# Query scores between the halves of the key scores, and two transfers issued earlier in a two-attention kernel

## The diff under test

Three edits. (1) On TensorE the first piece of a key tile is issued, then the query scores of the turn, then the remaining pieces of the key tile. (2) The store of the reciprocals to DRAM is issued at the start of its step, ahead of the load of the next head, of the context store and of the mask rows; in the phases of attention B VectorE takes the reciprocals one turn earlier. (3) In the last step of a phase the load of the next phase's first head is issued ahead of the mask rows (`qs<-mrows`), in all phases but the first.

```diff
 (SyncE, for k in range(STEPS[kind]))
+                    if kind != "T" and k == SPREAD_AT.get(kind):
+                        spread_reciprocals(kind, r, b)
                     if k < UP - 1 and kind != "T":
                         load_unit(kind, r, k + 1, b)
...
-                    if k == SPREAD_AT.get(kind):
+                    if kind == "T" and k == SPREAD_AT[kind]:
                         spread_reciprocals(kind, r, b)
+                    if k == UP - 1 and kind not in ("A0", "BE", "T"):
+                        load_unit(kind, r, UP, b)
                     if kind_at(kind, k, 1):
                         sp.wait_ge(mrow_sb, u)
...
-                    if k == UP - 1 and kind not in ("BE", "T"):
+                    if k == UP - 1 and kind == "A0":
                         load_unit(kind, r, UP, b)
 (VectorE)
-                        if NORMS.per[kind] and (k, i) == ((2, 7) if kind == "T" else (SPREAD_AT[kind], 0)):
+                        if NORMS.per[kind] and (k, i) == ((2, 7) if kind in ("BL", "BE", "T") else (SPREAD_AT[kind], 0)):
 (TensorE, for i in range(TURNS[kind]))
+                        rest = []
                         if j is not None:
-                            q, ky = qs[(k - 2) % RING], ks[(k - 2) % RING]
                             if i == 0:
                                 pe.wait_ge(mrow_in[(k - 2) % RING], 16 * (2 * ph + (k - 2) // RING + 1))
-                            for n, (lo, hi) in enumerate(pieces(which, j)):
-                                ...
-                                last.then_inc(s2_ready, 1)
+                            score_piece(kind, r, k, j, 0)
+                            rest = range(1, len(pieces(which, j)))
                         if kind != "T":
...
                             last.then_inc(s1_ready, 1)
+
+                        for n in rest:
+                            score_piece(kind, r, k, j, n)
```

More of the change, by code:

```diff
@@ L1140, in last_node @@
                     last.then_inc(fin_ps, 1)
+            def score_piece(kind, r, k, j, n):
+                which = kind_at(kind, k, 2)
+                q, ky = qs[(k - 2) % RING], ks[(k - 2) % RING]
+                lo, hi = pieces(which, j)[n]
+                x0 = piece_no(kind, k, j) + n
+                bank = s2[x0 % 2]
+                need(pe, exp_done, PIECES.before(kind, r) + x0 - 1)
+                for t, at, q0 in key_tiles(which, j):
+                    first, end = max(lo, at), min(hi, at + S - q0)
+                    if first >= end:
+                        continue
+                    diagonal = which == "A" and first == at
+                    last = mm_strips(bank[:, first - lo:end - lo], ky[0:KALL, t * 128:(t + 1) * 128],
+                                     q[0:KALL, q0 + first - at:q0 + end - at], stop=not diagonal)
+                    if diagonal:
+                        last = mm_strips(bank[:, at - lo:at - lo + 128], ident_h[:, :], mask_k[:, :],
+                                         start=False)
+                last.then_inc(s2_ready, 1)
             def phase(kind, r, c, b):
```

## The program it belongs to

```python
xn = layernorm(x)                                   # x: 2 x 1024 x 128
# attention A: 16 heads of 8, rotary embedding, causal
q, k, v = heads(xn @ qkv_w.T + qkv_b)
q, k = rope(q), rope(k)
s = where(causal, -max, q @ k.T / sqrt(8))
a = (softmax(s) @ v) @ out_w.T + out_b
# attention B: 6 nodes one after the other, 8 heads of 16, no mask
for c in range(6):                                  # nodes[-1] = xn
    q = ew[c,0] * (nodes[c-1] @ We[eq] + be[eq])
    k = ew[c,1] * (nodes[in_k] @ We[ek] + be[ek])
    v = ew[c,2] * (nodes[in_v] @ We[ev] + be[ev])
    nodes[c] = act_w[c] * mha(q, k, v, Wq[c], Wk[c], Wv[c], Wo[c]) + q
return x + a + layernorm(nodes[5])
```

## The kernel as it stood

| | us |
|---|---|
| median of 3 runs (1528.2 to 1532.68) | 1531.91 |
| the profiled execution's own time | 1524.57 |
| its span | 1522.8 |
| TensorE matmul busy | 1457.8 (96%) |
| VectorE busy | 1183.5 (78%) |
| of it the maxima, 1024 instructions, 1106 ns each in the mean | 1119.5 |
| ScalarE busy | 1113.5 (73%) |
| of it the exponentials, 1792 instructions, 600 ns each | 976.3 |
| ScalarE idle put down to TensorE's scores, ahead of the exponentials | 292.8 |
| VectorE idle put down to TensorE's scores, ahead of the maxima | 248.3 |
| TensorE idle put down to loads of keys, attention B / A | 9.5 / 5.6 |

### Profiler output for the unedited kernel

How to read it: one execution, slowest core, us unless ns; L and a number is a source line. 1 busy time by engine, 2 the same in 40 slices (tenths; PEclk the granted TensorE clock), 3 DMA queues, 4 the chain that set the end, 5 groups by cost and what they waited for, 6 DMA issues and landing times.

```text
span 1522.8 us, 62514 instructions
## 1 busy us (share of the span) xinstructions
PE 1457.8 (96%) x27498; PEld 736.3 (48%) x27498; DVE 1183.5 (78%) x1207; ACT 1113.5 (73%) x2219; POOL 445.3 (29%) x930
## 2 busy tenths in 40 slices
PE   6999999999999999999999999999999999999994
PEld 4567777644444444444444444444444444445431
DVE  7778777797878868788787787886877878878772
ACT  3377777677877877778777887887777877777681
POOL 5321114334322333133322332233323332230110
PEclk9899999999999999999999999999999999999996
DMA  7131112343232322323223223132232322321202
GB/s 242 47 110 48 48 54 89 110 137 113 94 99 73 119 91 72 97 100 101 96 78 98 100 87 106 65 124 91 72 95 100 106 93 75 104 94 58 66 30 58
DMA packets 116080, 138.53 MB, mean 91 GB/s; under 512 B 14945, under 2 KB 90466, under 8 KB 115682
## 3 DMA queue, kind: packets, MB, share of 16 engines
q1 hardware_dynamic: 115810, 134.54, 27.2%
HBM read 65.04 MB, written 62.39 MB: 84 GB/s over the span
## 4 chain that ended last, share of the span: by engine, by line
PE 82%; DMA 6%; ACT 4%; DVE 3%; issue 2%; SPq 2%; POOL 1%; ACTq 0%; DVEq 0%; POOLq 0%
PE s L959 51%; PE cps L1054 23%; PE misc L959 7%; DMA ks<-dram_qk_b 4%; ACT probs L740 3%; SPq L418 1%; DMA ks<-dram_qk_a 1%; SPq L495 1%; PE misc L954 1%; DVE neg_max L916 1%; DMA qs<-mrows 0%; DMA dram_raw_b<-csb 0%; DMA ctx_b<-dram_raw_b 0%; DVE fin L823 0%; POOL parts L564 0%
## 5 line engine op out<-in xcount | busy, mean ns | idle before, releaser
L916 DVE TENSOR_REDUCE neg_max<-s 128x1 f32<-128x1024 f32 (+7 forms) x1024 | 1119.5, 1106 | 298.5 <-PE s L959 248.3
L740 ACT ACTIVATE probs<-s 128x512 f32<-128x512 f32 x1792 | 976.3, 600 | 298.0 <-PE s L959 292.8
L959 PE MATMUL s<-qs,ks 99*32 99x512 bf16 (+2 forms) x7680 | 635.1, 373 | 3.7 <-ACT rec_b L740 0.2
L959 PE MATMUL s<-ks,qs 96*32 96x512 bf16 (+2 forms) x7680 | 570.8, 370 | 16.3 <-DMA ks<-dram_qk_b 9.5
L1054 PE MATMUL cps<-probs,vs 128*32 128x256 f32 (+1 forms) x7552 | 547.6, 368 | 0.3 <-ACT probs L740 0.3
L959 PEld LDWEIGHTS s<-qs,ks 99*32 99x32 bf16 x7680 | 219.9, 94 | 384.9 <-ACT probs L740 270.4
L1054 PEld LDWEIGHTS cps<-probs,vs 128*32 128x32 f32 x7552 | 234.5, 109 | 160.0 <-ACT probs L740 1.1
L596 POOL TENSOR_TENSOR mparts<-neg_max,zeros 128x8 bf16<-128x8 f32 x128 | 25.8, 201 | 830.8 <-DVE neg_max L916 830.5
L959 PEld LDWEIGHTS s<-ks,qs 96*32 96x32 bf16 x7680 | 209.9, 97 | 115.8 <-DMA ks<-dram_qk_b 13.1
L662 POOL TENSOR_TENSOR parts<-full,zeros 128x512 bf16<-128x512 f32 x48 | 61.5, 1282 | 77.7 <-ACT full L771 77.7
L959 PE MATMUL misc<-srcT,cur 128*32 128x512 f32 x544 | 70.7, 592 | 0.0
(11 more groups left out here) (122 smaller groups left out, 566.3 us busy)
## 6 DMA issues: line engine op xcount, KB each, us to landing
dram_qk_b<-parts SPq DMA_DIRECT2D x48, 384.0 KB, 3.2
qs<-dram_qk_b SPq DMA_DIRECT2D x96, 192.0 KB
ks<-dram_qk_b SPq DMA_DIRECT2D x96, 192.0 KB
dram_qk_b<-parts SPq DMA_DIRECT2D x48, 256.0 KB, 3.1
dram_raw_b<-csb SPq DMA_DIRECT2D x96, 128.0 KB, 4.4
dram_qk_b<-parts SPq DMA_DIRECT2D x48, 128.0 KB, 3.0
vsrc<-srcT SPq DMA_DIRECT2D x12, 512.0 KB, 3.3
ctx_b<-dram_raw_b SPq DMA_DIRECT2D x48, 128.0 KB
```

Of the source, the lines that this page charges most:

```text
L740: nc.scalar.activation(buf[:, lo:hi], s2[bank][:, 0:hi - lo], ACT.Exp, scale=scale).then_inc(exp_done, 1)
L916: last = ve.tensor_reduce(neg_max[k % 2][:, t:t + 1], s1[n % 2][:, lo:hi], AX.X, ALU.max, negate=True)
L959: last = te.matmul(dst[c0:c0 + STRIP, :], lhsT[:, c0:c0 + STRIP], rhs, start=start, stop=stop, tile_position=(0, c0))
```

## Timing with the edit

Change in run time: -4.5%.

| | before | changed |
|---|---|---|
| median, us | 1531.7 | 1460.48 (1458.21 to 1461.09) |
| ratio of the changed kernel to the one before | | 0.9546, 95% interval 0.9527 to 0.9565 |
| span of the profiled execution, us | 1522.8 | 1458.8 |
| TensorE / ScalarE busy, us | 1457.8 / 1113.5 | 1407.9 / 1167.2 |

The change makes the kernel 71 us faster; 1483 us was predicted.

What follows compares the result with a forecast made beforehand. The prediction took TensorE to set the pace, with ScalarE and TensorE waiting for each other once a turn. Gains of 32 + 3 + 8 + 6 = 49 us gave 1483 us, between 1460 and 1515.

Steps and rivals of the forecast that it cites:

- TensorE waits in each turn for the bank that ScalarE's second exponential reads: Second attention, ahead of the second half by key: the wait makes a surplus of about 0.065 us a turn.
- The order gives 32 us in attention B and 3 us in attention A: Query scores between the key halves: 32 of 50 us surplus gained in the second attention, 3 us in the first.
- The raw surplus of 0.065 us a turn: Second attention: a turn takes 1.37 us in mean against 1.30 unheld; over 768 turns the surplus is 50 us.
- the mask rows and the copies on ScalarE keep: Second attention: mask-row transfers, 5.14 us in the chain, and ScalarE copies keep some of the 50 us; 32 expected.
- The reciprocals' store gives 8 us and the load 6 us: Node update: store about 2 us earlier, 8 us gained of 10.3 idle; phase boundary: earlier load, 6 us of 15.
- The way to slower, VectorE's 1.23 us of each turn: Query block waiting for VectorE delays the second key half, starves ScalarE: 0.05 us a turn more, 1570 us; slower 0.04.

## Review

### Why the prediction was right in its direction and too small

Forecast were 1483 us, between 1460 and 1515; measured were 1460.48, at the very edge of that range. A step below is 8 turns of attention B; a plain step holds nothing else, a node step computes the next node, and a boundary step begins the next phase.

The main cause of the 71 us is twofold, and the parts need each other. The new order of the score blocks removes about 0.5 us from every plain step of attention B (10.99 to 10.49 us). The two earlier transfers shorten the chains that TensorE then has to wait for. With the old transfers the new order made only 12 us (1521.83 us); with the old order the new transfers made 33 us (1500.82 us); together they make 71 us, 26 more than the two alone. The reason: with the faster turns and the old transfers TensorE idles 23.2 us ahead of the node updates and 18.5 us ahead of the keys, where it idled 10.3 and 9.5 us in the kernel before; in the changed kernel both waits are gone.

- **TensorE waits in each turn for the bank that ScalarE's second exponential reads.** Right. With that exponential cut to half its columns and nothing else changed, plain steps fell from 10.99 to 10.47 us in the old order. With both halves by key put behind the query scores instead of around them, plain steps stayed at 10.96 us. So it is the distance between the halves that counts, not an earlier start of the query scores.
- **The order gives 32 us in attention B and 3 us in attention A.** Right in size, given the new transfers: with them the old order takes a ratio of 0.9791 and the new one 0.9546, a difference of 0.0245 or 38 us of 1531.7. The raw surplus of 0.065 us a turn was also right, 8 turns being 0.5 us. The six steps of a phase that are neither node nor boundary gave 0.26 to 0.48 us each instead of 0.5, 2.17 us together and not 3; how much of that the mask rows and the copies on ScalarE keep, as was forecast, no run separates. Attention A gave 0.2 us a step, over its 32 steps about 6 us where 3 were forecast.
- **The reciprocals' store gives 8 us and the load 6 us.** This is the step that failed: 14 us were taken where the two transfers alone made 33 us. The prediction took 8 of the 10.3 us of idle TensorE at the node update and 6 of 15 us at the loads of keys. In the traces both waits of attention B went all but whole: 1.17 us per node step and 0.83 per boundary, 2.8 us more where attention B begins (two steps there take 21.35 us before and 18.57 with the new transfers; before, TensorE waits 1.92 us for keys there and its granted clock then falls to 0.50, and with the new transfers it does not fall), and about 1 us in attention A, less about 2 us lost up to the end of its first phase. The spans of the two profiles, 1522.8 and 1500.5 us, differ by 22 us; of the other 10 us, 7 are the distance of the profiled execution of before from its median, and none of the 10 was traced to a cause.
- **The parts were summed, as if the waits were those of the old loop.** That is the deeper fault of the same step. The transfers take a fixed time while the turns get shorter. The chain to the node update runs through the read of the sums, the reciprocals, their store (about 4.6 us to landing), their read back and spread, and a product on GpSimd. From the read of the sums to that product it takes 20.0 us before, 20.2 with the new order alone and 17.1 in the changed kernel. The two steps ahead of the node step, behind which it must hide, shrink from 22.1 to 21.2 us. With the new order and the old store TensorE therefore idles 23.2 us in 10 phases instead of 10.3, and in 5 of the 10 the matmuls that follow run at the lower granted clock, 0.50 instead of 1.00, which costs about 1.6 us each time. At the boundary the idle time is 18.5 us in 12 instead of 9.5. So taking the reciprocals out of the change costs 33 us and taking the load out costs 21 us, not 8 and 6. The edit on the reciprocals has two parts, their earlier store and their taking one turn earlier on VectorE, and no run tried these apart. Nor is the margin wide: in the changed kernel that product ends only 0.1 to 1.4 us before TensorE uses it.
- **The way to slower, VectorE's 1.23 us of each turn.** It came only in small amounts: waits of TensorE for VectorE's maxima rose from 0.9 to 2.1 us, those of its weight loads from 1.5 to 13.1 us (39 of them), and VectorE still idles 167.8 us for TensorE's scores.

The Trainium skill says in "TensorE: Matmul & The Clock Gate", Part 1, that the throttled state, 1.2 GHz, is the default and that activity releases it to 2.4 GHz. The kernel with the new order alone shows both levels: 0.50 granted and 3.3 us for 16 matmuls after one pause, 1.00 and 1.7 us after another. Which of them is the default no run here shows.

### What to carry to other kernels

Where two engines pass two banks back and forth, look at the distance between the uses of the same bank and not at busy shares: TensorE was shown 96% busy and lost 0.065 us in each turn of 1.37. Put other work of the producer between the halves, so that a half's bank is free again when its turn comes. And before a loop is made faster, list the chains of transfers of fixed length that it hides, with their slack: each one that was about even can become a wait, as both did here, so start it earlier in the same edit and reckon the two gains together.

### What the runs showed of the hardware that was not expected

ScalarE's busy time rose from 1113.5 to 1167.2 us with the same instructions. The page has 600 ns as the mean of one exponential in both kernels, but summed busy times of 976.3 and 1051.7 us:

```profile
L744 ACT ACTIVATE probs<-s 128x512 f32<-128x512 f32 x1792 | 1051.7, 600 | 217.4 <-PE s L963 171.3
```

Two exponentials back to back take 1.08 us in the kernel before, not 1.20, as their recorded spans overlap; in the changed kernel, set apart by the query scores, each takes its whole 0.60, and two take 1.19:

```profile
886.44 1.19 ACT L744 ACTIVATE probs<-s 128x512 f32<-128x512 f32 x2
```

The Trainium skill fits this: "Perfetto Trace Analysis", Per-instruction lifecycle, says that a recorded span of ScalarE lasts until the last write is acknowledged, while the next instruction may begin its reads once the execution of the one ahead has ended. A busier engine was here no sign of more work.

The clock fell after short pauses. In the kernel with the new order alone it fell after TensorE had idled 1.81, 2.05, 2.28, 2.39 and 2.85 us, and did not after 1.97, 2.24, 2.29, 2.56 and 2.76 us in other phases of the same run. The length of the pause alone doesn't tell which. In the kernel before it fell where attention B begins, after a wait for keys (the granted clock of a stretch is its third number from the end):

```profile
288.66 0.62 PE L959 MATMUL s<-ks,qs 96*32 96x512 bf16 x8 [1.92 <-DMA ks<-dram_qk_b]
```

```profile
288.66:290.00 1.34, 1.34 (x28) 0.78 (x32) 0.60 (x1) 0.37 (x1) 0.00 (x0) 0.95 0.00 0
290.00:293.00 3.00, 3.00 (x48) 1.55 (x44) 2.92 (x3) 1.08 (x2) 0.00 (x0) 0.50 0.30 89
```

In the changed kernel it stays at 1.00 there, a small gain that the forecast did not count.
